# GpSimd makes a small operation between its indirect transfers in three series of a four-layer decoder kernel

## The edit

GpSimd raises a 128x4 tile of ones to the power of itself, into a tile that nobody reads, and waits for that operation before it goes on. It does so after every second transfer of the rows of half 1 in layer 0 (4 times), after every transfer that gathers the results of half 0 in layer 0 (8 times), and after every transfer of the rows of half 1 in layer 3 (4 times).

```diff
+        pause = sb("pause", [P, 4])
...
+        def pause_pool(pool):
+
+            one_ = route["one"][:, 0:4]
+            pool.tensor_tensor(pause[:, :], one_, one_, ALU.pow).then_inc(*pool_step.next())
+            pool.wait_ge(*pool_step.now())
+
         def scatter_rows_pool(pool, e, h):
...
                 for b in range(4):
                     pool.indirect_dma_start(rows_d[h], bass.IndirectOffsetOnAxis(ap=slots[:, h, 4 * k + b:4 * k + b + 1], axis=0),
                                             xc[:, 4 * h + b, :], None).then_inc(g["scattered"].sem, 16)
+                    if h and b % 2:
+                        pause_pool(pool)
 
         def gather_results_pool(pool, e, h):
...
                 for b in range(4):
                     pool.indirect_dma_start(e["back"][:, k, b, :], None, results_d[h], bass.IndirectOffsetOnAxis(
                         ap=slots[:, h, 4 * k + b:4 * k + b + 1], axis=0)).then_inc(g["gathered"].sem, 16)
+                    if not h:
+                        pause_pool(pool)
...
             for b in range(4):
                 pool.indirect_dma_start(rows3_d[h], bass.IndirectOffsetOnAxis(ap=slots[:, h, b:b + 1], axis=0),
                                         e3["sent"][h][:, b, :], None).then_inc(g["scattered"].sem, 16)
+                if h:
+                    pause_pool(pool)
```

## The computation

```python
# feed-forward of layer 0 (layer 3: the same with one expert for each token)
gate_logits = x @ gate_w + gate_b
topk_vals, topk_idx = jax.lax.top_k(gate_logits, K)
topk_w = jax.nn.softmax(topk_vals, axis=-1)
onehot = jax.nn.one_hot(topk_idx, n_experts, dtype=x.dtype)
comb = jnp.sum(onehot * topk_w[..., None], axis=2)
h = jax.nn.gelu(jnp.einsum('btd,edf->ebtf', x, w1) + b1[:, None, None, :], approximate=False)
y = jnp.einsum('ebtf,efd->ebtd', h, w2) + b2[:, None, None, :]
output = jnp.einsum('ebtd,bte->btd', y, comb)
```

## Where the time went without the edit

| | before |
|---|---|
| time, median of 3 runs | 1226.26 us (1219.45 to 1230.16) |
| the profiled execution | 1227.15 us, span 1225.4 us |
| granted TensorE clock, mean | 0.901 |
| busy PE / DVE / ACT / POOL | 972.8 / 746.4 / 616.1 / 397.1 us |
| GpSimd's indirect transfers | 62, between 286 and 1220 us of the span |

### One profiled run, no edit

The page is one execution under the profiler, slowest core; times in us unless marked ns, Lnnn a source line. Parts: engine busy times, 40 slices in busy tenths (PEclk is TensorE's granted clock), DMA queues, the critical chain, the costliest instruction groups (busy, mean ns, idle before and its releaser), DMA issues. The chain is left out here.

```text
span 1225.4 us, 21741 instructions
## 1 busy us (share of the span) xinstructions
PE 972.8 (79%) x7942; PEld 721.0 (59%) x7942; DVE 746.4 (61%) x1793; ACT 616.1 (50%) x1616; POOL 397.1 (32%) x498
## 2 busy tenths in 40 slices
PE   6358877884889686888998998999868995278687
PEld 4325545443886355677995775676537884044577
DVE  4788885783414756743336664766577766786533
ACT  1138775571444655645545775677403222376234
POOL 3288773662223134500002332333420003111234
PEclk9779998995899888998999999999988998598589
DMA  8900000004364000020000000000303000000261
GB/s 254 185 4 1 2 1 19 1 2 126 116 188 179 1 1 2 2 104 1 1 1 1 1 2 1 2 1 1 117 2 137 1 1 17 1 1 2 58 205 49
DMA packets 49977, 54.83 MB, mean 45 GB/s; under 512 B 12280, under 2 KB 41328, under 8 KB 48560
## 3 DMA queue, kind: packets, MB, share of 16 engines
q1 hardware_dynamic: 47760, 48.84, 13.7%
q0 software_dynamic: 2112, 4.60, 1.1%
HBM read 43.04 MB, written 10.91 MB: 44 GB/s over the span
## 5 line engine op out<-in xcount | busy, mean ns | idle before, releaser
L315 POOL TENSOR_TENSOR norm_rstd<-norm_std,minus_half 128x4 f32<-128x4 f32 x24 | 25.5, 1062 | 297.5 <-DVE norm_std L310 297.4
L2615 POOL TENSOR_TENSOR arena<-arena 128x512 f32<-128x512 f32 x64 | 66.7, 1042 | 150.0 <-DVE arena L2664 150.0
L2604 ACT ACTIVATE arena<-arena 128x128 f32<-128x128 f32 x256 | 99.2, 391 | 19.9 <-DVE arena L2631 19.9
L1321 ACT ACTIVATE arena<-bank,w_L_ffn_b1T 128x512 f32<-128x512 f32 x64 | 43.4, 689 | 52.6 <-PE bank L1263 52.4
L2627 DVE SCALAR_TENSOR_TENSOR arena<-bank,bufA 128x512 f32<-128x512 f32 x64 | 43.8, 685 | 35.2 <-PE bank L2553 35.2
L1583 ACT ACTIVATE arena<-bank,w_L_ffn_b1T 128x128 f32<-128x128 f32 x128 | 36.4, 371 | 55.7 <-PE bank L1572 38.8
L1263 PE MATMUL bank<-x_high,w_low 128*128 128x512 f32 x136 | 58.2, 428 | 5.7 <-DVE w_low L1272 4.8
L1298 PEld LDWEIGHTS bank<-bufB,arena 128*128 128x128 f32 x512 | 59.7, 192 | 1.2
L1298 PE MATMUL bank<-bufB,arena 128*128 128x128 f32 x512 | 60.0, 275 | 0.0
L542 PE MATMUL bank<-arena 128*128 128x512 f32 x64 | 38.2, 689 | 22.1 <-DVE arena L502 18.9
L1263 PE MATMUL bank<-x_high,w_high 128*128 128x512 f32 x136 | 55.2, 406 | 0.0
(11 more groups left out here) (529 smaller groups left out, 2762.1 us busy)
## 6 DMA issues: line engine op xcount, KB each, us to landing
bufB<-in_L_ffn_w SPq DMA_DIRECT2D x28, 256.0 KB
bufA<-in_L_ffn_w SPq DMA_DIRECT2D x2, 2048.0 KB, 9.9
bufB<-in_L_ffn_W SPq DMA_DIRECT2D x2, 2048.0 KB
bufB<-in_L_ffn_w SPq DMA_DIRECT2D x2, 2048.0 KB
arena<-in_L_ffn_w SPq DMA_DIRECT2D x12, 256.0 KB
rows_one<-blank SPq DMA_DIRECT2D x4, 704.0 KB, 12.5
bufA<-in_L_ffn_Wgu SPq DMA_DIRECT2D x1, 2304.0 KB, 9.2
bufA<-in_L_attn_Wqkv SPq DMA_DIRECT2D x1, 2048.0 KB, 7.8
```

The costliest lines, as they stand in the source:

```text
L1321: act.activation(m["h"][k % 2][:, f, :], banks[f][:, :], ACT.Gelu, bias=b1[:, c:c + 1]).then_inc(g["hidden"].sem, 1)
L2604: o = act.activation(tile, tile, ACT.Exp, bias=b2["mn"][n % 8][:, j:j + 1], scale=-1.0, accum_out=b2["sm"][n % 8][:, j:j + 1])
L2615: pool.tensor_tensor(tile, tile, bc(b2["rs"][n % 4], 2, P), ALU.mult).then_inc(g["over_sum"].sem, 1)
```

## Expected

Near the change, chains between engines were taken to bound the kernel. Layer 0's +4.9 us less layer 3's 6.3 gave -1.4 from 1226; with perhaps a little more won elsewhere, 1223 us, range 1210 to 1237.

## On the chip

The edit hardly moved the run time (+0.45%).

The changed kernel takes 1231.31 us (median of 42 runs) against 1225.76 us before (42 runs): ratio 1.0045, interval 1.0033 to 1.0058, so it is 0.45% slower. The forecast was 1223 us, 0.2% faster. Its first indirect transfer starts at 288.98 us instead of 286.73, so 2.25 us of every later shift arose ahead of the change.

The account below looks back on a forecast made before the run.

Parts of the forecast that it names:

- What the gather's pauses cost: Gather of half 0's results, layer 0: seven pauses delay the last transfer, which VectorE waits for, by about 7.7 us.
- a colder TensorE: Layer 0: TensorE at a lower clock adds about 1 us to its end.
- next to nothing comes back from the stall they remove: Gather of layer 0: ScalarE's removed 6.03 us stall is hidden behind VectorE's 10.26 us wait for the results.
- What the pauses in layer 0's rows give: Rows of half 1, layer 0: ScalarE's 5.78 us stall ends at the pause near 325, winning about 3.8 us.
- the later rows would still come before they are wanted: Rows of half 1, layer 0: delayed about 3.3 us by three pauses, they still arrive before they are needed.
- What the pauses in layer 3's rows give: Rows of half 1, layer 3: ScalarE's 5.31 us stall shrinks by some 4.3, slow tiles behind it by some 2 us.
- the delayed result stores would catch up before the end: Layer 3: result stores, held back about 3.3 us by the pauses, are no longer late at the end.
- The sum: Whole kernel: +4.9 us in layer 0 less 6.3 us in layer 3 makes -1.4 us from 1226.
- gains elsewhere: Tile chain: perhaps a little more won in other places, taking the forecast to 1223 us.

## Review

### Why the prediction was wrong

The main cause of the measured 0.45% is the pauses between the eight transfers that gather the results of half 0 of layer 0. VectorE waits for the last of them before it does anything else for the tiles. With these pauses alone the kernel took 1236.85 against 1226.92 us (ratio 1.0067, by which they cost 8.2 us); the whole change without them took 1222.02 against 1227.89 us (0.9948). A stall, below, is a time in which ScalarE stands still and the profile names no engine of the core as what released it.

**What the gather's pauses cost: right.** The prediction counted seven pauses of 1.1 us, 7.7 us, and about 1 us for a colder TensorE, one at the lower of its two clock levels. Alone they cost 8.2 us, with 2.9 us to either side. That next to nothing comes back from the stall they remove was also right: with them alone VectorE's add came 7.4 us later, of the 7.8 us that seven transfers at 2.37 instead of 1.26 us make. ScalarE's 6.03 us in the gather vanished, and TensorE then waited 12.56 us for VectorE in the changed kernel instead of 1.03 before. The Trainium skill, Perfetto Trace Analysis, section DMA Instruction — SWDGE (GPSIMD), says that the profile's end of such a transfer is the end of descriptor generation and not of the data's way. The trace agrees: before, the last transfer's record ended at 366.40 and VectorE went on at 368.00.

**What the pauses in layer 0's rows give: right in kind, probably too small.** The prediction gave 3.8 us for the stall that they remove. With them alone the kernel took 1220.82 against 1226.92 us, a ratio of 0.9943 or 7.0 us with 3.3 us to either side, so 3.8 us is just inside. In the profile the add of the results came 5.2 us sooner. That the later rows would still come before they are wanted was wrong: TensorE waited 2.10 us for them in the changed kernel and 2.19 us with these pauses alone, and the gain stayed in spite of it.

**What the pauses in layer 3's rows give: the step that failed.** The prediction said that ScalarE's 5.31 us there would shrink by 4.3, that 2 us of slow matmuls behind them would go too, and that the delayed result stores would catch up before the end; 6.3 us in all. With these pauses alone the ratio was 0.9997 (0.9967 to 1.0027): no gain, where 6.3 us would have been a ratio of 0.9949. The stores did catch up, and this was the trap: catching up means an unbroken run of eight transfers, and it is in such runs that ScalarE stands still. The stall of 5.91 us stood in that run. With five more pauses among the results it moved again, to the next unbroken run, 5.97 us long.

The trace before already had a sign of this. GpSimd's timeline there shows the last row transfer, the first result transfer and the last one before the stall ended:

```profile
1176.11 0.96 POOL L3470 DMA_INDIRECT rows_one<-bufA,slots  x1 [0.31 <-issue]
1177.38 0.96 POOL L3504 DMA_INDIRECT results_one<-arena,places  x1 [0.30 <-issue]
...
1181.77 0.96 POOL L3504 DMA_INDIRECT results_one<-arena,places  x1 [0.90 <-issue]
```

ScalarE's stall began at 1178.35 and ended at 1183.66. The four row transfers were over by 1177.07. Up to then ScalarE's longest idle time in the run was 1.84 us. The whole stall of 5.31 us thus stood behind them, among the result transfers that had run on without a break, and the change put no pause there. The time from the first row transfer of half 1 to the last result transfer was 46.87 us before, 46.18 in the changed kernel and 47.29 with the pauses in layer 3 alone.

**The sum.** For layer 0 the prediction had +4.9 us; less the 6.3 us of layer 3 that left -1.4 us, and 1.6 us more were taken off for gains elsewhere, for which it had no row. Without these two it says +4.9 us, and +5.6 us was measured. That it comes so close is partly luck: measured alone, the rows of layer 0 gave 7.0 us, its gather cost 8.2 us and the rows of layer 3 gave 0.4 us, which makes +0.8 us.

**What stays open.** The three parts alone give 0.9943 x 1.0067 x 0.9997 = 1.0007, the whole 1.0045. The three intervals together are about 0.5% wide to either side, so this may be chance. Up to VectorE's add of half 0's results the profiles add up (-5.2 and +7.4 us alone, +2.2 together). Up to its add of half 1's results, counted from the first indirect transfer, they do so too (-5.7 and +9.4 us alone, +3.4 together; 112.6 us before, and 112.0 and 112.5 in the two kernels with pauses in layer 3 only). A longer cold phase of TensorE in layer 0 therefore doesn't explain the difference.

Nor is it known what a run of transfers takes from the other engines. The stall is put down to no engine of the core, and the activation waits for TensorE's matmuls there. After the stall of layer 0's gather the next two activations started 2.29 us apart (365.91 and 368.20), a distance of cold matmuls, so TensorE itself may be what was held; the modelled ends of its records do not show it. A gap without an operation was not tried, so it is not shown whether it is the break that counts or the lower rate of transfers that comes with it.

The amount of DMA traffic is not the cause. The first window is the stall in layer 0's rows before, the second a stretch of the changed kernel's gather without a stall (window, us, busy us and instructions of PE, PEld, DVE, ACT and POOL, clock, DMA share, GB/s):

```profile
322.99:328.77 5.78, 3.13 (x26) 2.74 (x24) 2.62 (x14) 0.01 (x1) 4.48 (x5) 1.00 0.15 52
```

```profile
357.00:363.00 6.00, 6.00 (x56) 6.00 (x55) 0.00 (x0) 4.06 (x16) 5.09 (x6) 1.00 0.59 176
```

ScalarE stood still at a DMA share of 0.15 and worked on at 0.59.

### What to carry to other kernels

A small operation between indirect transfers is worth its price where only a later stage needs the transfers and the stalled chain is the one that sets the end (here the rows of layer 0: 7 us gained for four operations, 3.7 to 10.3), and it was a pure loss where an in-order engine already waited for the last transfer (the gather: 8 us lost). Before counting a removed stall as a gain, see what its condition is and where it will be met next: work that was held back returns as a burst, and a burst of transfers was the condition. Look also at which transfers of a run the stall stands in, for a break ahead of it is no break in it. Where two waits end at about the same time, as ScalarE's at 365.91 and VectorE's at 368.00, removing the one that ends first gave nothing.

### What the runs showed of the hardware that was not expected

Unbroken runs of GpSimd's indirect transfers, 1.26 us apart, came with a stall of ScalarE that no engine of the core releases. In the tile chains of the eight profiles there are 18 unbroken runs of seven or eight transfers, and each came with such a stall, of 4.61 to 7.49 us. With a break after every one or two transfers there was none during the broken series. After the first four transfers of the gather with one pause it was 2.34 us long; the four row transfers of half 0 in layer 3, outside the tile chain, had none.

In the kernel before the stall began 4.2, 3.3 and 6.1 us into the run. In the 18 runs it ended between 2.6 us ahead and 3.0 us behind the end of the run's last record. So it does not simply last until the run is over: with pauses in layer 0's rows alone ScalarE stood still for 4.80 us, went on in the middle of the gather (356.84) and soon waited another 3.24 us, until 361.23.

Another engine can be the one that stands still. In the gather of half 1's results, which no kernel breaks up, it was VectorE, for 6.14 us before and 7.54 us in the changed kernel. Whether this is the same stall was not tested.

TensorE's price for waiting was the same each time. After 12.56, 15.61 and 5.15 us of idle time the first eight matmuls took 2.08 us, and 1.06 us ahead of the 12.56 us, at the higher clock. In the stretch from 368 to 383 us the granted clock was 0.90 before and 0.55 in the changed kernel, where TensorE was busy 3.46 of the 15 us. The windows of before, then of after (the same columns as above):

```profile
368.00:383.00 15.00, 13.62 (x103) 12.98 (x103) 6.77 (x25) 7.35 (x25) 1.05 (x1) 0.90 0.12 36
```

```profile
368.00:383.00 15.00, 3.46 (x16) 3.46 (x17) 5.79 (x23) 1.14 (x4) 4.87 (x8) 0.55 0.09 26
```

Of the clock's two levels, 1.2 and 2.4 GHz, this is a stretch that was mostly at the lower one.
